# Relaid weights and groups of four batches in a conditional residual kernel

**Profile.** One profiled execution on the slowest core, in us unless ns is written; L12 is line 12 of the kernel. 1 busy time (PEld: TensorE's weight loads), 2 busy tenths in 40 slices (PEclk: granted clock), 3 DMA queues, 4 the chain that ended last, 5 costly groups with the idle time before them and its releaser, 6 DMA issues.

```text
span 330.6 us, 3122 instructions
## 1 busy us (share of the span) xinstructions
PE 260.7 (79%) x672; PEld 123.7 (37%) x672; DVE 169.6 (51%) x192; ACT 5.8 (2%) x9; POOL 60.9 (18%) x199
## 2 busy tenths in 40 slices
PE   4399999988897978977699879777977979887740
PEld 3244444433343433433244434333433434433310
DVE  0027677766364566455347536556553645645440
ACT  3300000000000000000000000000000000000000
POOL 0132223222122121212202212211212221212000
PEclk9969999999798999999879979999997998999995
DMA  8999999999999999999999999999999999999996
GB/s 221 350 423 418 428 428 425 427 428 425 426 428 428 428 427 428 428 428 426 425 428 427 428 428 428 427 428 428 427 428 428 428 426 427 428 425 428 428 426 259
DMA packets 22412, 137.47 MB, mean 416 GB/s; under 512 B 1156, under 2 KB 5252, under 8 KB 6276
## 3 DMA queue, kind: packets, MB, share of 16 engines
q1 hardware_dynamic: 13392, 70.26, 51.7%
q10 hardware_dynamic: 9012, 67.11, 48.0%
HBM read 70.26 MB, written 67.11 MB: 415 GB/s over the span
## 4 chain that ended last, share of the span: by engine, by line
DMA 46%; PE 41%; issue 5%; DVE 2%; SPq 2%; POOLq 0%; POOL 0%; DVEq 0%; ACTq 0%
PE ps_x L159 39%; DMA xs<-x 27%; DMA out<-xs 19%; PE ps_ab L147 2%; DVE xs L191 1%; SPq L88 1%; DVE m L183 1%; SPq L90 1%; POOLq L109 0%; POOLq L110 0%; POOL ab_sum L116 0%; POOL bw L115 0%; SPq L98 0%; ACTq L218 0%; POOL aT L114 0%
## 5 line engine op out<-in xcount | busy, mean ns | idle before, releaser
L159 PE MATMUL ps_x<-xs,m 128*128 128x512 f32 x512 | 245.7, 625 | 45.7 <-DMA xs<-x 29.1
L191 DVE TENSOR_TENSOR xs<-ps_x,xs 128x1024 f32<-128x1024 f32 x128 | 156.8, 1225 | 130.8 <-PE ps_x L159 130.8
L159 PEld LDWEIGHTS ps_x<-xs,m 128*128 128x128 f32 x512 | 97.1, 200 | 150.8 <-issue 133.1
L114 POOL COPY aT<-w0T_sb 128x128 f32 x64 | 18.5, 289 | 240.3 <-issue 239.1
L147 PEld LDWEIGHTS ps_ab<-bw,aT 128*128 128x128 f32 x128 | 24.6, 194 | 36.3 <-issue 34.4
L147 PE MATMUL ps_ab<-bw,aT 128*128 128x128 f32 x128 | 25.4, 281 | 5.8 <-POOL ab_sum L116 5.8
L116 POOL TENSOR_TENSOR ab_sum<-w_sb 128x128 f32 x64 | 29.0, 454 | 0.0
L183 DVE TENSOR_TENSOR m<-ps_ab,ab_sum 128x128 f32<-128x128 f32 x64 | 18.0, 281 | 18.5 <-PE ps_ab L147 18.5
L115 POOL COPY bw<-w_sb 128x128 f32 x64 | 18.8, 293 | 0.2 <-issue 0.2
L141 PE MATMUL ps_x<-ident,w_sb 128*128 128x128 f32 x32 | 5.9, 360 | 5.4 <-DMA w_sb<-w 5.4
L141 PEld LDWEIGHTS ps_x<-ident,w_sb 128*128 128x128 f32 x32 | 5.1, 189 | 6.1 <-issue 4.9
## 6 DMA issues: line engine op xcount, KB each, us to landing
xs<-x SPq DMA_DIRECT2D x32, 2048.0 KB, 39.2
out<-xs ACTq DMA_DIRECT2D x31, 2048.0 KB, 29.4
w_sb<-w SPq DMA_DIRECT2D x4, 512.0 KB, 5.9
out<-xs ACTq DMA_DIRECT2D x4, 512.0 KB, 10.8
subj_sb<-subj ACTq DMA_DIRECT2D x1, 0.2 KB
cond_sb<-cond ACTq DMA_DIRECT2D x1, 0.2 KB
w_sb<-w SPq DMA_DIRECT2D x1, 0.5 KB, 8.9
```

The source lines that it names most:

```text
L114: nc.gpsimd.tensor_copy(aT[:, k % 2, :], at).then_inc(picked, 1)
L159: last = nc.tensor.matmul(ps_x[:, h, n * BANK:(n + 1) * BANK], m[:, s % 2, :], xs[:, s, col:col + BANK], start=True, stop=True)
L191: nc.vector.tensor_tensor(xh, ps_x[:, h, :], xh, ALU.add).then_inc(half_added, 1)
```

**Timings so far.**

| what | before |
|---|---|
| median of 3 runs | 332.45 us (332.36 to 332.66) |
| profiled execution, span | 330.6 us |
| TensorE matmul busy | 260.7 us (79%) |
| VectorE busy | 169.6 us (51%) |
| GpSimd busy | 60.9 us (18%) |
| ScalarE busy | 5.8 us (2%) |
| DMA packets | 22412, 137.47 MB, mean 416 GB/s |

**Computes.**

```python
def l0(x, subjects, weights):              # weights: (32, 128, 128)
    return jnp.einsum('bct,bcd->bdt', x, weights[subjects])

def l1(x, condition, weights):             # weights: (16, 128, 128)
    return jnp.einsum('bct,bcd->bdt', x, weights[condition])

x = x + l0(x, itok_B_0_30, L0_cond_weights)
x = x + l1(x, itok_B_0_15, L1_cond_weights)
```

**Patch.** The host lays out `x` and `out` as 16 groups of (128 channels, 4 x 2048), so that the four batches of a group stand side by side in each partition's 32 KB. The weights come in one array with the channel first: the second set, then the first set already transposed. GpSimd no longer forms A + B; VectorE adds the identity to all of the second set once, and M = A·(B + I) + B. The sixteen slots become four groups of four. The first group is loaded, and the last group loaded and stored, by batches of 1 MB.

```diff
-    GROUP = 2
+    NGROUPS, C, RUN = x.shape
+    GROUP = 4
     SLOTS = 16
...
-            for p in range(W0_PARTS):
-                sp.dma_start(w0_sb[:, p * PART:(p + 1) * PART, :],
-                             w0_c[:, p * PART:(p + 1) * PART, :]).then_inc(w0_in[p], 16)
-            sp.dma_start(w1_sb[:, :, :], w1_c).then_inc(w1_in, 16)
-            for s in range(GROUPS):
-                sp.dma_start(xs[:, s * GROUP:(s + 1) * GROUP, :],
-                             x_c[:, s * GROUP:(s + 1) * GROUP, :]).then_inc(x_in[s], 16)
-            with sp.Fori(1, TURNS) as t:
+            sp.dma_start(w1_sb[:, :, :].rearrange("c s d -> c (s d)"),
+                         w[:, 0:S1, :].rearrange("c s d -> c (s d)")).then_inc(w1_in, 16)
+            sp.dma_start(w0T_sb[:, :, :].rearrange("c s d -> c (s d)"),
+                         w[:, S1:S1 + S0, :].rearrange("c s d -> c (s d)")).then_inc(w0_in, 16)
+            for n in range(GROUP):
+                sp.dma_start(xs[:, n, :], x[0, :, n * T:(n + 1) * T]).then_inc(x_in_first[n], 16)
+            for s in range(1, GROUPS):
+                sp.dma_start(slots_of(s), x[s, :, :]).then_inc(x_in[s], 16)
+            def load(t, s):
+                sp.wait_ge(x_out[s], 16 * t)
+                src = x[bass.ds(t * GROUPS + s, 1), :, :].rearrange("a c n -> c (a n)")
+                sp.dma_start(slots_of(s), src).then_inc(x_in[s], 16)
+            with sp.Fori(1, TURNS - 1) as t:
                 for s in range(GROUPS):
-                    sp.wait_ge(x_out[s], 16 * t)
-                    src = x_c[:, bass.ds(t * SLOTS + s * GROUP, GROUP), :]
-                    sp.dma_start(xs[:, s * GROUP:(s + 1) * GROUP, :], src).then_inc(x_in[s], 16)
+                    load(t, s)
+            for s in range(GROUPS - 1):
+                load(TURNS - 1, s)
+            sp.wait_ge(x_out[GROUPS - 1], 16 * (TURNS - 1))
+            for n in range(GROUP):
+                sp.dma_start(xs[:, SLOTS - GROUP + n, :],
+                             x[NGROUPS - 1, :, n * T:(n + 1) * T]).then_inc(x_in_last[n], 16)
...
                 nc.gpsimd.tensor_copy(aT[:, k % 2, :], at).then_inc(picked, 1)
-                nc.gpsimd.tensor_copy(bw[:, k % 2, :], bb).then_inc(picked, 1)
-                nc.gpsimd.tensor_tensor(ab_sum[:, k % 2, :], a, bb, ALU.add).then_inc(picked, 1)
+                nc.gpsimd.tensor_copy(bi[:, k % 2, :], b1i).then_inc(picked, 1)
+                nc.gpsimd.tensor_copy(bw[:, k % 2, :], b1).then_inc(picked, 1)
...
-            for g in range(TGROUPS):
-                first = g * PER_BANK
...
-                for n in range(PER_BANK):
-                    last = nc.tensor.transpose(bank[:, n * C:(n + 1) * C], w0_sb[:, first + n, :], ident[:, :])
-                last.then_inc(turned, 1)
...
+            dve.wait_ge(ident_done, 1)
+            dve.wait_ge(w1_in, 16)
+            nc.vector.tensor_tensor(w1i_sb[:, :, :], w1_sb[:, :, :],
+                                    ident[:, :].unsqueeze(1).to_broadcast([C, S1, C]),
+                                    ALU.add).then_inc(w1i_done, 1)
...
-                nc.vector.tensor_tensor(m[:, k % 2, :], ps_ab[:, k % 2, 0:C], ab_sum[:, k % 2, :],
+                nc.vector.tensor_tensor(m[:, k % 2, :], ps_ab[:, k % 2, 0:C], bw[:, k % 2, :],
                                         ALU.add).then_inc(m_done, 1)
...
-            for n in range(2 * (BATCH - GROUP), 2 * BATCH):
-                b, h = n // 2, n % 2 * HALF
-                act.wait_ge(half_added, n + 1)
-                act.dma_start(out[b, :, h:h + HALF], xs[:, b % SLOTS, h:h + HALF]).then_inc(x_out_last, 16)
+            for n in range(GROUP):
+                b = BATCH - GROUP + n
+                act.wait_ge(half_added, 2 * b + 2)
+                act.dma_start(out[NGROUPS - 1, :, n * T:(n + 1) * T],
+                              xs[:, b % SLOTS, :]).then_inc(x_out_last, 16)
```

More of the change, by code:

```diff
@@ L16, with cond_resid_kernel @@
 from contextlib import ExitStack
-def cond_resid_kernel(nc, x, subj, cond, w0, w1, out):
+def cond_resid_kernel(nc, x, idx, w, out):
     f32 = mybir.dt.float32
     ALU = mybir.AluOpType
-    ACT = mybir.ActivationFunctionType
-    BATCH, C, T = x.shape
-    S0, S1 = w0.shape[0], w1.shape[0]
+    NGROUPS, C, RUN = x.shape
+    GROUP = 4
+    T = RUN // GROUP
+    BATCH = NGROUPS * GROUP
+    S1 = 16
+    S0 = w.shape[1] - S1
     BANK = 512
@@ L28, in cond_resid_kernel @@
     SLOTS = 16
-    GROUP = 2
     GROUPS = SLOTS // GROUP
     TURNS = BATCH // SLOTS
[L32 to L42, removed]
+    assert C == 128 and HALF == 2 * BANK and BATCH == TURNS * SLOTS
     ctx = ExitStack()
@@ L67, in cond_resid_kernel @@
         idx_in = sem("idx_in")
-        w0_in = [sem(f"w0_in{p}") for p in range(W0_PARTS)]
         w1_in = sem("w1_in")
+        w0_in = sem("w0_in")
         x_in = [sem(f"x_in{s}") for s in range(GROUPS)]
         x_out = [sem(f"x_out{s}") for s in range(GROUPS)]
+        x_in_first = [sem(f"x_in_first{n}") for n in range(GROUP)]
+        x_in_last = [sem(f"x_in_last{n}") for n in range(GROUP)]
         x_out_last = sem("x_out_last")
@@ L74, in cond_resid_kernel @@
         ident_done = sem("ident_done")
-        turned = sem("turned")
-        turned_out = sem("turned_out")
+        w1i_done = sem("w1i_done")
         picked = sem("picked")
@@ L81, in cond_resid_kernel, with slots_of @@
         half_added = sem("half_added")
+        def slots_of(s):
+            return xs[:, s * GROUP:(s + 1) * GROUP, :].rearrange("c g t -> c (g t)")
         block = ctx.enter_context(nc.Block())
@@ L131, in _, with product_x @@
         def _(pe):
-            pe.wait_ge(ident_done, 1)
-            for g in range(TGROUPS):
-                first = g * PER_BANK
[L135 to L139, removed]
-                for n in range(PER_BANK):
-                    last = nc.tensor.transpose(bank[:, n * C:(n + 1) * C], w0_sb[:, first + n, :], ident[:, :])
-                last.then_inc(turned, 1)
             def product_ab(b, k):
                 pe.wait_ge(picked, b * 3 + 3)
-                nc.tensor.matmul(ps_ab[:, k % 2, 0:C], aT[:, k % 2, :], bw[:, k % 2, :],
+                nc.tensor.matmul(ps_ab[:, k % 2, 0:C], aT[:, k % 2, :], bi[:, k % 2, :],
                                  start=True, stop=True).then_inc(ab_done, 1)
-            def product_x(t, s, first):
+            def product_x(t, s, first, final):
                 b = t * SLOTS + s
                 pe.wait_ge(m_done, b + 1)
-                pe.wait_ge(x_in[s // GROUP], t * 16 + 16)
+                if first and s < GROUP:
+                    pe.wait_ge(x_in_first[s], 16)
+                elif final and s >= SLOTS - GROUP:
+                    pe.wait_ge(x_in_last[s - (SLOTS - GROUP)], 16)
+                elif s < GROUP:
+                    pe.wait_ge(x_in[0], t * 16)
+                else:
+                    pe.wait_ge(x_in[s // GROUP], t * 16 + 16)
                 for h in range(2):
@@ L166, in turn @@
                         product_ab(t * SLOTS + (s + 1), s + 1)
-                    product_x(t, s, first)
-            pe.wait_ge(turned_out, TGROUPS)
+                    product_x(t, s, first, final)
             product_ab(0, 0)
@@ L206, in _ @@
         def _(act):
[L207 to L213, removed]
+            act.dma_start(idx_sb[:, :], idx.rearrange("(a n) -> a n", a=1)).then_inc(idx_in, 16)
             def store(t, s):
[L216 to L219, removed]
+                g = t * GROUPS + s
+                act.wait_ge(half_added, (g + 1) * 2 * GROUP)
+                act.dma_start(out[bass.ds(g, 1), :, :].rearrange("a c n -> c (a n)"),
+                              slots_of(s)).then_inc(x_out[s], 16)
             with act.Fori(0, TURNS - 1) as t:
@@ L240 @@
     from concourse.bass_utils import run_bass_kernel_spmd
-    nc = bacc.Bacc("TRN2", target_bir_lowering=False, num_devices=1)
-    arrays, args = {}, []
-    for name, a in (("x", x), ("subj", itok_B_0_30), ("cond", itok_B_0_15),
-                    ("w0", L0_cond_weights), ("w1", L1_cond_weights)):
-        arrays[name] = np.ascontiguousarray(a)
-        args.append(nc.dram_tensor(name, arrays[name].shape, mybir.dt.from_np(arrays[name].dtype),
-                                   kind="ExternalInput").ap())
+    B, C, T = x.shape
+    group = 4
+    arrays = {
+        "x": np.ascontiguousarray(np.asarray(x).reshape(B // group, group, C, T).transpose(0, 2, 1, 3)
+                                  .reshape(B // group, C, group * T)),
+        "idx": np.concatenate([np.asarray(itok_B_0_30), np.asarray(itok_B_0_15)]),
+        "w": np.ascontiguousarray(np.concatenate([np.asarray(L1_cond_weights).transpose(1, 0, 2),
+                                                  np.asarray(L0_cond_weights).transpose(2, 0, 1)], axis=1)),
+    }
+    nc = bacc.Bacc("TRN2", target_bir_lowering=False, num_devices=1)
+    args = [nc.dram_tensor(name, a.shape, mybir.dt.from_np(a.dtype), kind="ExternalInput").ap()
```

(4 more changed lines are left out.)

26 lines of the change are left out of this document (12 added, 14 removed).

**After the run.** The edit saved 1.1% of the run time.

| what | before | after |
|---|---|---|
| median | 332.44 us (332.36 to 332.66) | 329.01 us (328.52 to 329.32) |
| ratio | | 0.9893, 95% interval 0.9879 to 0.9907 |
| profiled execution, span | 330.6 us | 327.0 us |
| DMA packets | 22412 | 6201 |

The change is worth 3.4 us. The stretches of the kernel after answer to the earlier trace rows; this kernel has no ScalarE work, so that column is gone.

What follows compares the result with a forecast made beforehand. The prediction took the kernel to be bound by its transfers, bytes unchanged: 332.45 us less 3.5 us at the start and 1 us for bigger packets gives about 328 us; predicted 328.0 us, range 323.5 to 330.5.

Steps and rivals of the forecast that it cites:

- Transfers bound the kernel: From 100 to 300 us the DMA share is 1.01 at 427 to 428 GB/s; TensorE busy about 81 of each 100 us.
- The start would give 3.5 us: In the first 15 us, 5.5 us are lost; relaid weights with longer runs recover about 3.5 us, slow moving with busy engines.
- Bigger packets would give 1 us: For x and out, 32 KB runs could save some overhead of each packet, counted as 1 us.
- The way to slower that the prediction named: In the bulk, 32 KB runs move at a lower rate, such as 415 GB/s, giving about 338 us; chance of slower 0.10.
- Coarser groups would not starve the queues: Per group of four, matmuls take 15.4 us against 19.6 us of moving; about three of four groups stay in a queue.
- The loss at the end "stays": In the last 6 us, 3.5 us are lost to draining, and the change leaves this as it is.

**Why the prediction was right in its sum and wrong at the end.**

The main cause of the measured gain is the layout of the weights. Their loads, which open the kernel, had runs of 512 bytes and moved at 294 GB/s from 5 to 10 us; with runs of 8 and 16 KB, in the changed kernel, they moved at 436. With the relaid weights alone the kernel took 0.9922 of the time before, 2.6 us less, where the whole change took 0.9893 of it, 3.4 us less by the medians; with the whole change but the weights in 512-byte runs again, it took 0.9966, so 2.4 us were lost. Long runs of `x` give a second gain, of which the change loses most at its end.

- **Transfers bound the kernel.** Right. After the change the DMA engines are still fully busy from 30 to 300 us, with TensorE busy for 228 of those 270 us.
- **The start would give 3.5 us.** Right in kind, too large in size. Of the 5.5 us lost in the first 15 us, against a steady rate of 428 GB/s, the prediction let only the idle part of the first 5 us stay, 1.95 us. After the change the first stretch moves 215 GB/s, which is 2.5 us lost against 428, so the first 15 us gained 3.0 us. Alone it was worth 2.4 to 2.6 us of time. The Trainium skill, "DMA: Bandwidth & Descriptors", section "Specifications", gives 512 bytes as the least transfer for line rate. The trace disagrees for these loads: runs of exactly 512 bytes moved at 290 to 294 GB/s from 5 to 10 us with the engines busy, runs of 8 and 16 KB at 415 to 436 in four kernels.
- **Bigger packets would give 1 us.** Right in direction, too small. The stretch from 30 to 300 us went from 427 to 430 GB/s, 0.84 MB more or 2.0 us. The first 30 us moved 1.63 MB more, worth 3.8 us, and 0.8 us of these lie after the first 15 us, behind the weights. With the last load also in 32 KB runs the kernel took 0.9825 of the time before, and with 8 KB runs throughout, groups of four and the relaid weights, 0.9920: the long runs can be worth 3.2 us. The way to slower that the prediction named, that 32 KB runs move at 415 GB/s, did not come.
- **Coarser groups would not starve the queues.** Right for the middle. With groups of four and 8 KB runs the kernel took 0.9920, with groups of two, the same runs and the same weights 0.9922: the group size by itself moved nothing that can be told from noise, though the two also cut their last transfers differently.
- **The loss at the end "stays".** This step failed. The prediction counted 3.5 us lost while the last transfers drain, of which 0.4 us lie behind the end of the span, and put no change on it. The loss after 300 us grew from 3.2 to 5.4 us. The two DMA queues took turns by packets and not by bytes: from 276 to 293 us, with both full, the stores moved 198 packets and the loads 195, but 5.96 MB against 1.42 MB, since the stores of whole groups had 32 KB runs and the last group's loads, cut by batches, 8 KB. When the stores paused, the loads caught up, but 0.20 MB were left at 302 us when more 32 KB stores came, and these took until 316 us. Of the last load packets, from 308.8 to 314.9 us, five came 1.5 us apart, which is the time of one 32 KB packet (1.21 us) and one 8 KB packet (0.31 us) in this trace. The last load landed 42.6 us after its issue, and the transfers then all but stopped, 92 GB/s from 318 to 323 us, while the last batch was computed. With that load in one 4 MB transfer of 32 KB runs the 4 MB landed after 27.0 us, and the time fell by 2.3 us. With 8 KB runs on both sides both queues moved 720 packets from 273 to 299 us, and the gap was gone too, with the loads still cut by batches. The Trainium skill says in "DMA: Bandwidth & Descriptors", section "Queues, rings and completion order", that each DMA engine alternates between its queues packet by packet; these counts agree.

So the sum, 328 us against 329.01 us measured, came out near partly by luck, as its errors offset each other: in the trace the start gave 0.5 us less than forecast, the long runs 1.8 us more (2.8 us), and a loss of 2.2 us at the end was left out, together 0.9 us. The finer last load was written into the change and stood in the diff; what the prediction did not ask is what its shorter runs would compete with.

What stays open: with the last load whole the stretch after 300 us still lost 3.8 us, of which a dip at 310 to 314 us (379 GB/s) is about 0.5 us. The rest lies mainly after 320 us, where the last stores end raggedly, and was not taken apart. Why the last 0.20 MB of loads lagged behind the others is not shown either. And no run separates the length of the weights' runs from the 64 KB steps between them, which the relaid weights remove together.

**What to carry to other kernels.**

Where transfers bound a kernel, look at stretches in which the engines are busy and the rate is low: there the runs may be too short, as here, and it is the layout in HBM that pays. When two queues are both full, give their transfers runs of like length; a load cut finer so as to arrive sooner can arrive much later if the cut shortens its runs beside long-run stores. Judge a change to granularity by its last loads: when they land, and what is left to move after them.

**What the runs showed of the hardware that was not expected.**

- Shares of two full queues followed packets: 198 and 195 packets were 5.96 and 1.42 MB (runs of 32 KB against 8 KB), and 720 and 720 packets, with runs of 8 KB on both sides, were 5.76 and 5.37 MB.
- Weights in runs of 512 bytes moved at 294 GB/s in packets of 512 bytes and at 290 GB/s in packets of 2 KB.
- Going from 8 to 32 KB runs raised the rate from 427 to between 430 and 432 GB/s, in three kernels with 32 KB runs against three with 8 KB.
- The late load cost clock as well. TensorE idled for 5.8 us until it landed, and its granted clock was at 0.50 of full speed (1.2 of 2.4 GHz) when the last batch began, so that its 8 matmuls took 5.28 us where a batch in steady work takes 3.44 us.
- The end of the transfers was ragged: at 320 to 322 us of the changed kernel 25 GB/s moved at a DMA share of 0.06, which is the share of one engine of sixteen.
